# Two layers of attention: first layer's transposes in rounded fp32, one a group for the maxima, and value outputs of two head groups in one bank

## The edit

The transposes of the norms, of the maxima, of the outputs and back read their fp32 data as rounded fp32 (`F32R`), with a rounded identity that is now made at the start. The parts of a group's maxima lie side by side, so that one transpose of 32 columns replaces four of 8. The values of two groups lie in one array, 27 columns for a head of each, so that the value products of both groups add up in one bank: rows 0 to 8 of a head's 32 rows are those of the first group, rows 9 to 17 those of the second. The outputs are copied, transposed and divided once for two groups. The bias of the values is added in smaller pieces.

```diff
-            for g4 in range(4):
-                at = place(t0[r] + gs * (g4 + 1) + 4, ("ot", r, g4), *late)
+            for h2 in range(2):
+                at = place(t0[r] + gs * 2 * (h2 + 1) + 4, ("ot", r, h2), *late)
...
-        v0 = sb("v0", [128, 2, 4, H, 32])
+        V0 = 232
+        v0 = {0: sb("v0_own", [128, 2, 4, V0]), 1: sb("v0_ctx", [128, 2, 2, V0])}
         few_rows = sb("few_rows", [128, S], F32R)
-        m_rows, ones_row, zero_row = few_rows[0:8], few_rows[32:36].bitcast(F32), few_rows[64:68].bitcast(F32)
+        m_rows, ones_row, zero_row = few_rows[0:32, 0:128], few_rows[32:36].bitcast(F32), few_rows[64:68].bitcast(F32)
...
-                        pool.dma_start(q0[r % 2][4::32, 2 * g4:2 * g4 + 2].bitcast(F32),
-                                       m_rows.bitcast(F32)).then_inc(m_moved, 16)
+                        pool.dma_start(
+                            q0[r % 2][4::32, 2 * g4:2 * g4 + 2].bitcast(F32).rearrange("m p (t n) -> m p t n", t=QT),
+                            m_rows.bitcast(F32)).then_inc(m_moved, 16)
...
-                for r in (2, 3):
-                    if g == T0[r] + steps0(r) + 5:
-
-                        wait_values0(pool, r)
-                        pool.memset(v0[:, r % 2, 1], 0.0).then_inc(v0_cleared, 1)
-                        pool.wait_ge(v0_cleared, 2 * r - 3)
-                        pool.memset(v0[0:SK - 128, r % 2, 1, :, 8:9], 1.0).then_inc(v0_cleared, 1)
...
-                    last = pe.transpose(ps_g[:, 128 * t:128 * t + 128], xn[:, t, :], ident[:])
+                    last = pe.transpose(ps_g[:, 128 * t:128 * t + 128].bitcast(F32R), xn_r[:, t, :], ident_r[:])
...
                     pe.wait_ge(parts_done, n + 1)
+                    last = pe.transpose(ps_g[0:32, 0:128].bitcast(F32R),
+                                        neg_parts_r[:, n % 2].rearrange("q e l p t -> q (e l p t)"), ident_r[:])
+                elif kind == "ot":
+                    r, h2 = job[1:]
+
+                    pe.wait_ge(o_ext_copied, half_index(r, h2) + 1)
                     for t in range(QT):
-                        last = pe.transpose(ps_g[0:8, 128 * t:128 * t + 128],
-                                            neg_parts[:, n % 2, t].rearrange("q e l p -> q (e l p)"), ident[:])
-                elif kind == "ot":
-                    r, g4 = job[1:]
-
-                    pe.wait_ge(o_ext_copied, group_index(r, g4) + 1)
-                    for t in range(QT):
-                        last = pe.transpose(ps_g[:, 128 * t:128 * t + 128], o_ext[:, 128 * t:128 * t + 128], ident[:])
+                        last = pe.transpose(ps_g[:, 128 * t:128 * t + 128].bitcast(F32R),
+                                            o_ext_r[:, 128 * t:128 * t + 128], ident_r[:])
...
-                        last = pe.transpose(ps_g[:, 128 * t:128 * t + 128], o_q[:, t, :], ident[:])
+                        last = pe.transpose(ps_g[:, 128 * t:128 * t + 128].bitcast(F32R), o_q_r[:, t, :], ident_r[:])
...
-                    last = pe.matmul(ps_o[32 * j:32 * j + 32, cols], v0[:, r % 2, kt, 4 * g4 + j, :],
-                                     p_t[:, n % NPT, j, cols], start=kt == 0 and half == 0,
-                                     stop=kt == key_tiles(r) - 1, skip_group_check=True)
+                    col = 27 * (4 * h2 + j) + 9 * gi
+                    last = pe.matmul(ps_o[32 * j:32 * j + 32, cols], v0[a][:, q % 2, kt, col:col + 32],
+                                     p_t[:, n % NPT, j, cols], start=gi == 0 and kt == 0 and half == 0,
+                                     stop=gi == 1 and kt == key_tiles(r) - 1, skip_group_check=True)
...
-                act.activation(m_rows, ps_g[0:8, :], ACT.Copy).then_inc(taken["act"], 1)
+                act.activation(m_rows, ps_g[0:32, 0:128], ACT.Copy).then_inc(taken["act"], 1)
...
-                    dve.reciprocal(inverse[:], rows[:, :, :, 8]).then_inc(inverse_ready, 1)
-                    if r > 0 and g4 == 0:
+                    dve.reciprocal(inverse[:], rows[:, :, :, 8:18:9]).then_inc(inverse_ready, 1)
+                    if r > 0 and h2 == 0:
...
+                    for gi in range(2):
+                        first = 64 * h2 + 32 * gi
+                        last = dve.tensor_tensor(
+                            o_q[:, :, first:first + 32].rearrange("q t (j d) -> q t j d", j=4),
+                            rows[:, :, :, 9 * gi:9 * gi + 8],
+                            inverse[:, :, :, gi, None].to_broadcast([128, QT, 4, 8]), ALU.mult)
+                    return last.then_inc(taken["dve"], 1)
...
-                    if own:
-                        return dve.tensor_tensor(
-                            v0[:, r % 2, :, :, 0:8], bank.rearrange("k (t h d) -> k t h d", t=4, d=8),
-                            bias[:, None].to_broadcast([128, 4, H, 8]), ALU.add).then_inc(taken["dve"], 1)
...
+                    for kts in ([slice(0, 4)] if own else [slice(0, 1), slice(1, 2)]):
...
+                        for t in range(nt):
+                            for gi in range(2):
+                                last = dve.tensor_tensor(values[:, t, :, :, 18 * gi:18 * gi + 8], products[:, t, :, gi],
+                                                         bias[:, :, gi], ALU.add)
+                    return last.then_inc(taken["dve"], 1)
...
+            dve.wait_ge(ident_done, 4)
+            dve.tensor_copy(ident_r[:], ident[:]).then_inc(ident_done, 1)
```

More of the change, by code:

```diff
@@ L74, in group_index, with half_index @@
     return 4 * r + g4
+def half_index(r, h2):
+    return 2 * r + h2
 def slice_index(r, g4, kt):
@@ L361, in sums_ready_at @@
     for r in range(FIRST_1):
-        g4, rest = divmod(g - T0[r] - 3, group_steps(r))
-        if rest == 0 and 1 <= g4 <= 4:
-            return r, g4 - 1
+        h2, rest = divmod(g - T0[r] - 3, 2 * group_steps(r))
+        if rest == 0 and 1 <= h2 <= 2:
+            return r, h2 - 1
     return None
@@ L421, in build @@
         c_t = sb("c_t", [C, NQ, 256])
-        xn = sb("xn", [128, QT, D])
         stats = sb("stats", [128, QT, 6])
@@ L435, in build @@
         p_t = sb("p_t", [128, NPT, 4, S])
-        v0 = sb("v0", [128, 2, 4, H, 32])
+        V0 = 232
+        v0 = {0: sb("v0_own", [128, 2, 4, V0]), 1: sb("v0_ctx", [128, 2, 2, V0])}
         few_rows = sb("few_rows", [128, S], F32R)
-        m_rows, ones_row, zero_row = few_rows[0:8], few_rows[32:36].bitcast(F32), few_rows[64:68].bitcast(F32)
+        m_rows, ones_row, zero_row = few_rows[0:32, 0:128], few_rows[32:36].bitcast(F32), few_rows[64:68].bitcast(F32)
         neg0 = sb("neg0", [128, 2, QT, 2, 2])
[L442 to L446, removed]
+        inverse = sb("inverse", [128, QT, 4, 2])
+        xn, xn_r = [at(name, [128, QT, D], REGION - 2048, dt) for name, dt in (("xn", F32), ("xn_r", F32R))]
+        o_ext, o_ext_r = [at(name, [128, S], REGION - 4096, dt) for name, dt in (("o_ext", F32), ("o_ext_r", F32R))]
+        o_q, o_q_r = [at(name, [128, QT, D], REGION - 6144, dt) for name, dt in (("o_q", F32), ("o_q_r", F32R))]
+        neg_parts, neg_parts_r = [at(name, [128, 2, 2, 2, 2, QT], REGION - 6400, dt)
+                                  for name, dt in (("neg_parts", F32), ("neg_parts_r", F32R))]
+        ident_r = at("ident_r", [128, 128], REGION - 6912, F32R)
         o_back = o_q[:].rearrange("q t n -> q (t n)")
@@ L474, in build @@
                       for name, dt in (("y_t", F32), ("y_t_r", F32R))]
-        ident_r = at("ident_r", [128, 128], REGION + 4 * S * (8 + NV + NO + 2 * NP), F32R)
         KP, TAILS = 160, 384
@@ L491, in build @@
         ident_done = sem("ident_done")
-        ident_r_done = sem("ident_r_done")
         rows_cleared = [sem("rows_cleared0"), sem("rows_cleared1")]
@@ L495, in build @@
         v0_ready = sem("v0_ready")
-        v0_cleared = sem("v0_cleared")
         scale_done = sem("scale_done")
@@ L665, in _ @@
                         wait_filled(pool, ("mt", (n - 2) // 4, (n - 2) % 4))
-                    pool.tensor_tensor(neg_parts[:, n % 2, :, :, 0, :].bitcast(F32R), neg0[:, n % 2],
-                                       one[:, :, None, None].to_broadcast([128, QT, 2, 2]), ALU.mult).then_inc(
+                    whole = neg0[:, n % 2].rearrange("q t e p -> q e p t")
+                    pool.tensor_tensor(neg_parts[:, n % 2, :, 0].bitcast(F32R), whole,
+                                       one[:, :, None, None].to_broadcast([128, 2, 2, QT]), ALU.mult).then_inc(
                                            parts_hi_done, 1)
                     pool.wait_ge(parts_hi_done, n + 1)
-                    pool.tensor_tensor(neg_parts[:, n % 2, :, :, 1, :], neg0[:, n % 2],
-                                       neg_parts[:, n % 2, :, :, 0, :], ALU.subtract).then_inc(parts_done, 1)
+                    pool.tensor_tensor(neg_parts[:, n % 2, :, 1], whole, neg_parts[:, n % 2, :, 0],
+                                       ALU.subtract).then_inc(parts_done, 1)
```

(86 more changed lines are left out.)

## The computation

```python
h = _layernorm(x, ln1_g, ln1_b)
x = x + _mha(h, h, ...)              # 16 heads of dimension 8, 512 keys
h = _layernorm(x, ln2_g, ln2_b)
x = x + _mha(h, context, ...)        # 154 keys
h = _layernorm(x, ln3_g, ln3_b)
h = jax.nn.gelu(h @ mlp_w1.T + mlp_b1, approximate=False) @ mlp_w2.T + mlp_b2
x = x + h
# in _mha:
scores = jnp.einsum('bhqd,bhkd->bhqk', q, k) * HD ** (-0.5)
p = jax.nn.softmax(scores, axis=-1)
o = jnp.einsum('bhqk,bhkd->bhqd', p, v)
return o.transpose(0, 2, 1, 3).reshape(b, -1, WIDTH) @ wo.T + bo
```

## Baseline

| what | value |
|---|---|
| time, median of 3 runs | 1244.95 us (1243.34 to 1246.14) |
| time of the profiled execution | 1247.46 us |
| its span, granted TensorE clock | 1245.6 us, 0.982 |
| busy over the span: TensorE, VectorE, ScalarE, GpSimd | 1160.6, 849.1, 809.4, 106.1 us |
| busy in 180 to 240 us (self-attention runs): TensorE, VectorE, ScalarE | 57.10, 54.36, 46.96 us |
| busy in 300 to 360 us (context runs): TensorE, VectorE, ScalarE | 50.86, 31.53, 36.01 us |
| ScalarE's copy of a group's maxima (8x512), of its outputs (128x512), mean | 572, 590 ns |

### Its profile

How to read it: one execution, slowest core, us unless ns; L and a number is a source line. 1 busy time by engine, 2 the same in 40 slices (tenths; PEclk the granted TensorE clock), 3 DMA queues, 4 the chain that set the end, 5 groups by cost and what they waited for, 6 DMA issues and landing times.

```text
span 1245.6 us, 20356 instructions
## 1 busy us (share of the span) xinstructions
PE 1160.6 (93%) x7328; PEld 578.1 (46%) x7328; DVE 849.1 (68%) x1808; ACT 809.4 (65%) x1788; POOL 106.1 (9%) x169
## 2 busy tenths in 40 slices
PE   4899999999877989999999999999999999998976
PEld 2334444444444344444544564435454446554633
DVE  3788989856653458676576777766757676886753
ACT  3267777787565676767577757766757775776530
POOL 6110110111111101000000000000000000000000
PEclk9999999999988999999999999999999999998997
DMA  3312231213210000000000000000000000000000
GB/s 98 96 39 47 62 76 39 78 29 86 68 26 2 1 1 1 1 1 1 1 1 1 1 2 1 2 1 9 1 2 1 1 1 1 1 1 1 10 1 17
DMA packets 17482, 25.11 MB, mean 20 GB/s; under 512 B 5352, under 2 KB 9448, under 8 KB 17000
## 3 DMA queue, kind: packets, MB, share of 16 engines
q1 hardware_dynamic: 15912, 22.00, 6.8%
q0 software_dynamic: 1472, 1.82, 0.5%
HBM read 7.72 MB, written 1.05 MB: 7 GB/s over the span
## 4 chain that ended last, share of the span: by engine, by line
PE 79%; DVE 9%; ACT 7%; issue 3%; POOL 1%; DMA 1%; SPq 0%; ACTq 0%; DVEq 0%; POOLq 0%
PE ps_a L940 14%; PE ps_o L986 10%; PE ps_g L738 8%; PE ps_b L956 8%; PE ps_o L918 5%; PE ps_o L990 4%; PE ps_g L860 3%; PE ps_b L881 3%; PE ps_g L771 3%; PE ps_g L748 3%; ACT p_t L1053 3%; PE ps_a L898 3%; PE ps_g L838 2%; DVE neg L1319 2%; PE ps_b L965 2%
## 5 line engine op out<-in xcount | busy, mean ns | idle before, releaser
L1098 ACT ACTIVATE p_t<-ps_b 128x512 f32<-128x512 f32 x320 | 177.5, 597 | 165.2 <-PE ps_b L956 112.0
L1053 ACT ACTIVATE p_t<-ps_a 128x512 f32<-128x512 f32 (+1 forms) x384 | 207.7, 594 | 106.9 <-PE ps_a L898 103.5
L1330 DVE TENSOR_REDUCE neg_max<-ps_a 128x2 f32<-128x1024 f32 (+1 forms) x192 | 207.0, 1078 | 52.9 <-PE ps_a L940 51.0
L940 PE MATMUL ps_a<-k,q 64*128 64x512 f32 (+1 forms) x1024 | 196.8, 480 | 2.6 <-ACT p L1077 2.6
L1077 ACT ACTIVATE p<-ps_a,neg_max 128x512 f32<-128x512 f32 x256 | 173.8, 689 | 7.0 <-DVE neg_max L1330 6.9
L986 PE MATMUL ps_o<-p_t,v 128*64 128x512 f32 x512 | 138.8, 621 | 0.0
L956 PEld LDWEIGHTS ps_b<-ident_r,p_r 128*128 128x128 f32 x1024 | 94.8, 141 | 93.5 <-issue 63.1
L940 PEld LDWEIGHTS ps_a<-k,q 64*128 64x128 f32 x1024 | 75.9, 186 | 120.8 <-issue 103.2
L918 PE MATMUL ps_o<-p_t,v 128*32 128x256 f32 x1536 | 124.7, 397 | 7.3 <-issue 6.6
L738 PE MATMUL ps_g<-h_t,w 128*128 128x512 f32 x216 | 123.4, 654 | 3.9 <-DVE q_parts L1273 2.4
L1319 DVE TENSOR_REDUCE neg<-ps_b 128x1 f32<-128x512 f32 x171 | 112.4, 684 | 14.1 <-PE ps_b L881 13.3
(11 more groups left out here) (123 smaller groups left out, 1468.0 us busy)
## 6 DMA issues: line engine op xcount, KB each, us to landing
q<-q_parts SPq DMA_DIRECT2D x128, 64.0 KB, 2.1
k<-k_parts SPq DMA_DIRECT2D x64, 64.0 KB, 2.0
w<-wimg_dram SPq DMA_DIRECT2D x2, 1024.0 KB, 5.2
k<-k_parts SPq DMA_DIRECT2D x64, 19.2 KB, 1.8
w<-wimg_dram SPq DMA_DIRECT2D x1, 1088.0 KB, 5.3
xs<-x_dram POOLq DMA_DIRECT2D x4, 256.0 KB, 4.4
out_dram<-xs SPq DMA_DIRECT2D x4, 256.0 KB, 2.6
w<-wimg_dram SPq DMA_DIRECT2D x1, 960.0 KB, 5.0
```

The costliest lines, as they stand in the source:

```text
L940: last = pe.matmul(ps_a[:, 2 * (n % 2) + e, nk * pp:nk * pp + nk], q1[64 * e:64 * e + 64, par, pp, 128 * i:128 * i + 128], k1[64 * e:64 * ...
L1053: act.activation(p_t[0:kn, m % NPT, 2 * pp + e, :], ps_a[0:kn, n % 3, :], ACT.Exp).then_inc(exp0_done[e], 1)
L1098: act.activation(p_t[:, 2 * par + half, :, cols], ps_b[:, half, :].rearrange("k (n q) -> k n q", n=4), ACT.Copy).then_inc(pt_copied, 1)
L1330: dve.tensor_reduce(neg_max[:, n % NR, :, 0:np_], ps_a[:, banks, 0:np_ * nk].rearrange("q e (p k) -> q e p k", p=np_), AX.X, ALU.max, nega ...
```

## Expected

It took VectorE's reductions and TensorE's in-order jobs to bound the first layer. Gains of 33 us, less 8 us of bias pieces (4 us returned by reciprocals) and 8 us absorbed by VectorE, gave about 21 us off: 1224 us, range 1211 to 1237.

## Measured

The edit saved 1.4% of the run time.

The kernel after takes 1227.40 us (median of 4 runs, 1223.19 to 1229.74), the kernel before 1244.41 us in the same comparison: the ratio is 0.9856, 95% interval 0.983 to 0.9882, or 14.7 to 21.2 us less. The profiled execution took 1223.19 us, its span is 1221.4 us at a granted clock of 0.983.

What follows compares the result with a forecast made beforehand.

Steps and rivals of the forecast that it cites:

- TensorE executes the jobs of the first layer in order between its steps: First layer, roughly the first 430 us: TensorE passes through jobs in program order; two jobs cost eight steps about 1.2 us.
- Which wait limits a step: Self-attention maxima runs: VectorE and TensorE share the limit; context runs: VectorE only half busy, jobs fully on TensorE's path.
- 16 output jobs of 0.6 us each: First layer: 64 of 128 output transposes go, so 16 output jobs save 0.6 us each, 10 us.
- the waits behind copies: ScalarE loses 16 copies of 0.59 us and its maxima copy narrows, shortening TensorE's waits behind both, perhaps 5 us.
- the price of the maxima job: First layer: 96 of 128 maxima transposes go; one job saves about 0.4 us, 32 of them 13 us.
- the rounded form: Transposes reading rounded fp32 save 0.15 us in some 34 jobs left, 5 us.
- VectorE's extra work: Value bias in eight pieces of 269 ns: 1.5 us more a self-attention run, 0.5 us a context run, 8 us.
- The reciprocals: VectorE's reciprocals that go give back 4 us against the 8 us of added bias pieces.
- steps that VectorE's reductions limit: Where VectorE limits the steps, about half of those groups' gain turns into nothing, 8 us.
- the 33 us of gains: Sum of 13 us maxima jobs, 10 us output jobs, 5 us rounded form and 5 us waits behind copies.
- the about 12 us that were set against them: Losses: 8 us for bias pieces less 4 us for reciprocals, and 8 us of gain lost where VectorE limits steps.

## Looking back

### Why the prediction was right, and where it was not

The forecast was 21 us off the time, to 1224 us, and 1211 to 1237 us as range; the kernel after takes 17 us less, 1227.4 us. The direction was right, and so was the idea that TensorE executes the jobs of the first layer in order between its steps and that what they occupy there is paid for. Which wait limits a step was not. Below, single parts are taken out of the kernel after. "At one clock" means brought to the same granted clock of TensorE, by 0.63 us for each 0.001.

**The main cause is the paired outputs.** With the paired outputs as the only part of the change the kernel took 1231.41 us against 1244.73 us before, ratio 0.9887 (0.9868 to 0.9905); with the pairing taken out of the whole change it took 1233.47 us, ratio 0.9924 (0.9899 to 0.9948), where the whole gives 0.9856 (0.983 to 0.9882). Brought to one granted clock that is 10 to 13 us of 21 us. The forecast had 10 us on 16 output jobs of 0.6 us each, and part of 5 us on the waits behind copies. The size of one job was about right: a step in which it vanished fell from 1.97 to 1.23 us in a self-attention run and from 3.19 to 2.42 us in a context run.

**What in the pairing pays** is mostly TensorE's time for the transposes that are gone. With the outputs unpaired again a step with an output job takes 1.70 us instead of 1.23 us in a self-attention run, just the 0.47 us of its four transposes, and 3.17 us instead of 2.42 us in a context run, where 0.28 us more are a wait for the shared bank. For the 16 jobs that gives an estimate of 9.8 us, and undoing the pairing cost 9.8 ± 1.1 us at one clock. With the remaining output transposes done twice the kernel lost less, 3.2 ± 1.1 us at one clock; four transposes right behind four others lengthen a step by only 0.34 us, and why the whole lost even less than 16 times that is open. The waits of TensorE's weight loads behind the copy of the outputs, for which the forecast had part of its 5 us, hardly changed: 3.1 us before and 2.9 us after.

**The step that failed is the price of the maxima job**: 0.4 us saved in each of 32 jobs, 13 us. The 0.4 us are there where nothing else limits the step (1.80 to 1.40 us), and about half of them belong to the rounded form (1.76 us with four plain transposes, 1.56 us with four rounded ones, 1.40 us with one). In the 28 steps whose jobs are the same before and after, this job's steps together fell by 8.0 us instead of the 11 us of that price (70.68 to 62.64 us in the traces); with four rounded transposes and the wide copy put back they take 66.61 us. The whole kernel then lost 2.5 ± 1.1 us at one clock. Form and single transpose together are worth 8.5 us at one clock, against the 13 + 5 us of the forecast.

What limits the other steps is ScalarE's copy of the outputs, a wait that the forecast did not put against this job. Where the copy stands in the same step, the value products behind the transposes wait for its end. One such step takes 1.84 us in every kernel: before, the copy ends at 168.55 us and the value products start at 168.62 us; after, they are 163.30 and 163.37 us. The profile names no releaser at these two starts; the program makes the products wait for the copy. Pairing leaves half of these copies, so it also lets the maxima job gain in other steps: a step that fell from 1.80 to 1.40 us takes 1.79 us when the outputs are unpaired again, with the single transpose in place.

Saved time also came back as a new wait. In the kernel after, the products that read the moved maxima had to wait for the DMA in a step without a job, which took 1.85 us instead of 1.23 us. The timeline after shows it (start us, duration us):

```profile
180.34 1.27 POOL L699 TENSOR_TENSOR xs<-xs,w 128x512 f32<-128x512 f32 x1 [1.23 <-DVE xn L1314]
...
181.56 0.65 POOL L687 DMA_DIRECT2D q<-few_rows  x1
...
185.20 0.50 PE L891 MATMUL ps_a<-k,q 64*128 64x512 f32 x1
186.02 0.19 PEld L908 LDWEIGHTS ps_a<-q,k 64*128 64x128 f32 x2 [0.64 <-DMA q<-few_rows]
186.02 0.50 PE L908 MATMUL ps_a<-q,k 64*128 64x512 f32 x2 [0.32 <-DMA q<-few_rows]
```

GpSimd was still adding a bias when the maxima were ready, so the move was issued late, 5.3 us after the start of the step that holds its job. It was just as late before. What changed is that the five steps in front of its reader took 8.9 us instead of 9.6 us, and that this move took 4.4 us to land, where the same one before took 3.8 us and the median is 2.0 us; worked out from these times, either alone would have left almost no wait. The lag between a job and its reader is counted in steps here, so it shrinks when the steps do.

**The rounded form** had 5 us in the forecast: 3.8 ± 1.1 us at one clock. A step with an output job takes 1.82 us with plain fp32 and 1.70 us with the rounded form.

**VectorE's extra work** was over-priced: a piece of the value bias took 217 ns, so a self-attention run pays 8 x 0.217 - 0.69 = 1.05 us more and not 1.5 us. The reciprocals gave less: 8.1 us became 5.6 us, not 4 us less, as one of 32 elements takes 349 ns where one of 16 took 253 ns. The forecast also took 8 us off for steps that VectorE's reductions limit; in the steps looked at here it was the copy of the outputs that ate the gain. That the sum still comes to the 21 us at one clock is luck: the 33 us of gains were too large by about the 12 us that were set against them.

**The granted clock was not in the forecast.** At one clock the whole change is worth 21.1 ± 0.9 us, and the medians show 17.0 us. The executions of the kernel after had a median granted clock of 0.977, those before 0.983; at 0.63 us for each 0.001 that is 3.8 us, nearly the whole difference. The three kernels with all parts of the change in them (the change itself, with the freed places left empty, with the output transposes twice) had 0.973 to 0.977, the four that lack one or two parts 0.982 to 0.985. That lighter jobs make the clock fall more often is a guess from this order; no run shows it apart.

### What to carry to other kernels

Price a small job on an in-order engine by the step it stands in, with its wait for a shared bank and for any copy that ends in the same step: leaving a whole job out saved 0.75 us in a step where its transposes were 0.47 us, making it shorter saved 0.4 us in one step and nothing in another, where the next products waited for a copy. When an undone part seems to cost nothing, compare at the same granted clock first: here plain fp32 looked 1.3 us faster and was 3.8 us slower at one clock, with 0.0075 of clock between the two medians. And where a transfer is hidden by a lag counted in steps, faster steps uncover it.

### What the runs showed of the hardware

The granted clock had only two levels in these traces, full and half (2.4 and 1.2 GHz). One stretch at half clock, in the first layer's first MLP, began right after TensorE had stood. Three windows of the kernel after (start:end; length, busy time of each engine with its instructions, granted clock, DMA share, GB/s):

```profile
320.00:329.00 9.00, 7.92 (x60) 3.28 (x56) 5.04 (x10) 3.64 (x9) 1.03 (x3) 1.00 0.29 63
329.00:332.40 3.40, 0.50 (x5) 0.12 (x3) 0.86 (x2) 3.37 (x4) 0.00 (x0) 1.00 0.23 57
332.40:339.20 6.80, 4.72 (x24) 3.72 (x24) 0.00 (x0) 3.08 (x6) 0.60 (x1) 0.50 0.29 72
```

The second window is the wait for ScalarE's Gelu: TensorE was busy for 0.50 of 3.40 us. In the third the clock is at half, and the first 16 products of the MLP take 3.78 us where the next 16, at full clock, take 2.05 us, 1.7 us lost beside the wait:

```profile
333.08 1.08 PE L929 MATMUL ps_o<-p_t,v_ctx 128*32 128x256 f32 x8 [3.57 <-issue]
335.57 3.78 PE L781 MATMUL ps_g<-w,hidden 128*128 128x128 f32 x16 [1.41 <-ACT few_rows L1149]
...
341.47 2.05 PE L781 MATMUL ps_g<-w,hidden 128*128 128x128 f32 x16 [0.43 <-DVE o_q L1216]
```

The Trainium skill, page "TensorE: Matmul & The Clock Gate", section "What's actually happening", names the same two levels and says that activity is what releases the throttle; the three windows agree with both.

The move of a group's 16 KB of maxima landed in a median of 1.9 us before and 2.0 us after, although it now starts from 32 partitions with 128 elements each instead of 8 with 512. By the Trainium skill, page "DMA: Bandwidth & Descriptors", section "Anatomy of one DMA — SWDGE (gpsimd) path", a transfer on GpSimd's path has a fixed part of about 2.0 us and a part that grows with its size, bytes / 436e9 s; these medians agree. Single moves took up to 5.2 us. The eight moves of the two traces that were issued within 2.5 us after a load of 0.8 to 1.1 MB of weights took 3.4 to 5.2 us to land, all others 1.8 to 3.9 us; no run shows apart that the load is the reason.

Four transposes of rounded fp32 that follow each other held the next product back by 0.47 us (307.72 to 308.19 us with unpaired outputs), four of plain fp32 by about 0.58 us (315.86 to 316.44 us before): the form is worth a fifth of them.
